# DLRM tower: a new order of tile products, layers and dense products on TensorE

**Profiler page.** How to read it: one execution, slowest core, us unless ns; L and a number is a source line. 1 busy time by engine, 2 the same in 40 slices (tenths; PEclk the granted TensorE clock), 3 DMA queues, 4 the chain that set the end, 5 groups by cost and what they waited for, 6 DMA issues and landing times.

```text
span 120.2 us, 2505 instructions
## 1 busy us (share of the span) xinstructions
PE 104.5 (87%) x1011; PEld 87.8 (73%) x1011; DVE 61.0 (51%) x117; ACT 47.5 (39%) x97; POOL 64.5 (54%) x71
## 2 busy tenths in 40 slices
PE   4999999999999999969688997997950299799993
PEld 4796667877878888859487995976940299499890
DVE  4299599997997999827124221032700002145221
ACT  4242907509609850056824623214650020444121
POOL 2777777767777777777777677776500000000000
PEclk9999999999999999999999999999999756999999
DMA  3799999999999321122233232121211000000000
GB/s 76 227 266 265 244 235 236 241 258 231 238 201 235 103 57 44 44 48 63 63 85 84 57 91 68 48 67 44 70 28 34 6 0 0 0 5 0 5 0 1
DMA packets 7779, 12.23 MB, mean 102 GB/s; under 512 B 2832, under 2 KB 3722, under 8 KB 7767
## 3 DMA queue, kind: packets, MB, share of 16 engines
q1 hardware_dynamic: 5699, 7.85, 27.4%
q0 software_dynamic: 2048, 4.20, 13.8%
q10 hardware_dynamic: 20, 0.02, 0.1%
HBM read 11.48 MB, written 0.00 MB: 96 GB/s over the span
## 4 chain that ended last, share of the span: by engine, by line
PE 71%; SPq 10%; ACT 6%; DVE 4%; DMA 3%; issue 2%; another core or an unknown queue 1%; POOL 0%; POOLq 0%
PE pair_ps L486 29%; PE id_ps L544 13%; SPq L235 10%; PE pair_ps L601 9%; PE turn_ps L514 5%; PE pair_ps L615 5%; DMA pairs<-gram 3%; PE id_ps L480 3%; ACT cols L364 3%; PE turn_ps L523 3%; DVE gram L197 2%; PE pair_ps L560 1%; PE pair_ps L623 1%; PE pair_ps L587 1%
## 5 line engine op out<-in xcount | busy, mean ns | idle before, releaser
L251 POOL DMA_INDIRECT rows<-tbl,index x64 | 63.7, 996 | 20.8 <-issue 19.2
L277 DVE TENSOR_SCALAR hot<-hot_id,row_no 125x1024 fp32r<-125x1024 f32 x40 | 28.6, 756 | 0.1
L486 PE MATMUL pair_ps<-hot,table_hi 125*128 125x512 f32 x80 | 26.0, 410 | 0.0
L486 PE MATMUL pair_ps<-hot,table_lo 125*128 125x512 f32 x80 | 24.7, 392 | 0.0
L544 PE MATMUL id_ps<-cols 128*64 128x52 f32 x512 | 17.3, 223 | 3.9 <-ACT cols L364 3.2
L197 DVE COPY gram<-id_ps 27x208 f32<-27x208 f32 x32 | 11.7, 364 | 16.9 <-PE id_ps L544 14.8
L601 PE MATMUL pair_ps<-pairs,w1p 126*128 126x128 f32 (+1 forms) x96 | 14.2, 315 | 6.8 <-DMA pairs<-gram 6.8
L544 PEld LDWEIGHTS id_ps<-cols 128*64 128x64 f32 x512 | 16.1, 138 | 5.6 <-ACT cols L364 4.1
L601 PEld LDWEIGHTS pair_ps<-pairs,w1p 126*128 126x128 f32 (+1 forms) x96 | 13.5, 226 | 7.3 <-DMA pairs<-gram 7.2
L486 PEld LDWEIGHTS pair_ps<-hot,table_hi 125*128 125x128 f32 x80 | 14.9, 195 | 4.9 <-issue 1.4
L486 PEld LDWEIGHTS pair_ps<-hot,table_lo 125*128 125x128 f32 x80 | 15.0, 188 | 3.2
(11 more groups left out here) (37 smaller groups left out, 57.0 us busy)
## 6 DMA issues: line engine op xcount, KB each, us to landing
table<-tbl SPq DMA_DIRECT2D x20, 224.0 KB
rows<-tbl,index POOLq DMA_INDIRECT x64, 5.8
w1p<-w_pairs SPq DMA_DIRECT2D x1, 756.0 KB
table<-tbl SPq DMA_DIRECT2D x20, 26.0 KB
w1d<-w_dense SPq DMA_DIRECT2D x1, 512.0 KB, 9.1
w2s<-w SPq DMA_DIRECT2D x1, 512.0 KB
dense_cols<-dense SPq DMA_DIRECT2D x1, 256.0 KB, 7.9
pairs<-gram SPq DMA_DIRECT2D x3, 39.0 KB
```

The lines of the kernel that those rows point to most:

```text
L251: pool.indirect_dma_start(rows[:, t, n, :], None, tables[f], bass.IndirectOffsetOnAxis(index[:, t, f:f + 1], 0)) \
L277: nc.vector.tensor_scalar(hot[:, n % NX, :], hot_id[:, p % 2, :], row_no[:, c:c + 1], None, ALU.is_equal).then_inc(hot_ready, 1)
L486: return nc.tensor.matmul(pair_ps[p % 2][:, n * B:(n + 1) * B], (table_hi[:, p % 2, n, c * D:(c + 1) * D], table_lo[:, p % 2, n, c * D:(c ...
```

**Old kernel.**

| what | value |
|---|---|
| time, median of 3 (lowest, highest) | 121.48 us (121.26, 123.11) |
| the profiled execution's own time | 122.02 us |
| its span in the trace | 120.2 us |
| PE busy, weight load | 104.5 us, 87.8 us |
| DVE, ACT, POOL busy | 61.0, 47.5, 64.5 us |
| PE busy from 90 to 95 us, granted clock | 0.00 us, 0.95 |
| PE busy from 95 to 100 us, granted clock | 4.75 us, 0.50 |
| granted clock in every 5 us from 0 to 90 us | 1.00 |
| share of the chain: PE, sync queue's issues, ACT, DVE, DMA | 71%, 10%, 6%, 4%, 3% |

**Computes.**

```python
e = jnp.stack([tbl_0[ids[:, 0]], ..., tbl_25[ids[:, 25]]], axis=1)      # (512, 26, 128)
combined = jnp.concatenate([dense[:, None, :], e], axis=1)              # (512, 27, 128)
inter = jnp.einsum('bnd,bmd->bnm', combined, combined)[:, TRIU_I, TRIU_J]  # 351 pairs
h = jnp.concatenate([dense, inter, dense], axis=1)                      # (512, 607)
h = jnp.maximum(h @ W_top1 + b_top1, 0.0)                               # 512
h = jnp.maximum(h @ W_top2 + b_top2, 0.0)                               # 256
y = h @ W_top3
```

**Patch.** On TensorE the order becomes: products of tile 0, one turn, dense products of tile 0, products of tile 1, two turns, layers of tile 0, two turns, dense products of tile 1, products of tile 2, layers of tile 1, three turns, dense products and layers of tile 2, one turn, dense products and products of tile 3, its pairs and layers. VectorE and ScalarE follow the new order. The first three groups of tile 1 are turned behind look-up pairs 3 and 4, and those of tile 0 behind pairs 1 to 3. `hot_row` and `pick_row` get 128 partitions, zero beyond the first ten, and the first warm-up has 3 products, not 5. Tile 3's `pairs_ps[2]` lies in another PSUM bank. Tiles 0 to 2 keep their transfers, as before (`ND = 3`).

```diff
-NWARM = (5, 6, 3)
+NWARM = (3, 6, 3)
+ND = 3
 NCOLD = len(COLD)
 SLOTS = [f + 1 for f in COLD] + [f + 1 for f in HOT] + [0]
 DENSE = NS - 1
 
 def first_turns(p):
 
-    return ((), (0,), (1,), (2,), (3,))[p]
+    return ((), ((0, 0),), ((0, 1), (0, 2)), ((0, 3), (1, 0)), ((1, 1), (1, 2)))[p]
 
 
 def run_columns(g):
...
-        hot_row = sb("hot_row", [NH, B], fp32r)
-        pick_row = sb("pick_row", [NH, NH, HP], fp32r)
+        hot_row = sb("hot_row", [P, B], fp32r)
+        pick_row = sb("pick_row", [P, NH, HP], fp32r)
         with ExitStack() as lookups:
             def lookup_sb(name, shape, dt=fp32):
                 return lookups.enter_context(nc.sbuf_tensor(name, shape, dt))
...
-        pairs_ps = [flat_ps, h2_ps, turn_ps[0]]
+        pairs_ps = [flat_ps, h2_ps, gram_ps[0]]
 
         ids_loaded = sem("ids_loaded")
         dense_loaded = sem("dense_loaded")
...
+            nc.vector.memset(hot_row[:].bitcast(fp32), 0.0).then_inc(rows_zeroed, 1)
             dve.wait_ge(ident_ready, 1)
-            nc.vector.tensor_copy(pick_row[:], ident[0:NH, 0:NH].unsqueeze(2).to_broadcast([NH, NH, HP])) \
+            nc.vector.tensor_copy(pick_row[:], ident[:, 0:NH].unsqueeze(2).to_broadcast([P, NH, HP])) \
                 .then_inc(ids_ready, 1)
             dve.wait_ge(hot_ids_loaded, 16)
-            nc.vector.tensor_copy(hot_row[:], hot_int[:]).then_inc(ids_ready, 1)
+            dve.wait_ge(rows_zeroed, 1)
+            nc.vector.tensor_copy(hot_row[0:NH, :], hot_int[:]).then_inc(ids_ready, 1)
             dve.wait_ge(ids_spread, 1)
             nc.vector.tensor_copy(hot_id[:, 0, B:2 * B], id_ps[0:HP, B:2 * B]).then_inc(first_ids_stored, 1)
             dve.wait_ge(row_ready, 1)
...
             pick_tile(0)
             pick_tile(1)
             store_layers(0)
+            pick_tile(2)
             store_layers(1)
-            pick_tile(2)
             store_layers(2)
             pick_tile(3)
-            store_pairs()
+            store_pairs(3)
             store_layers(3)
 
         @block.scalar
...
-                for g in first_turns(p):
-                    store_group(0, g)
+                for t, g in first_turns(p):
+                    store_group(t, g)
             pick_tile(0)
-            for g in range(4):
-                store_group(1, g)
+            store_group(1, 3)
             pick_tile(1)
             for g in range(2):
                 store_group(2, g)
-            store_layers(0)
+            store_h1(0)
+            store_h2(0)
+            store_y(0)
             store_group(2, 2)
-            store_layers(1)
             store_group(2, 3)
             pick_tile(2)
+            store_h1(1)
+            store_h2(1)
+            store_y(1)
             for g in range(3):
                 store_group(3, g)
-            store_layers(2)
+            store_h1(2)
+            store_h2(2)
+            store_y(2)
             store_group(3, 3)
             pick_tile(3)
-            store_flat()
-            store_layers(3)
+            store_flat(3)
+            store_h1(3)
+            store_h2(3)
+            store_y(3)
 
...
-                for g in first_turns(p):
-                    turn_group(0, g)
-            def layers(t):
+                for t, g in first_turns(p):
+                    turn_group(t, g)
+            def dense(t):
                 for half in range(2):
                     layer_1_dense(t, half)
-                if t == NT - 1:
-                    flatten()
-                    turn_pairs()
-                layer_1(t)
-                layer_2(t)
-                layer_3(t)
 
             multiply(0)
-            for g in range(4):
-                turn_group(1, g)
+            turn_group(1, 3)
+            dense(0)
             multiply(1)
             for g in range(2):
                 turn_group(2, g)
-            layers(0)
+            layer_1(0)
+            layer_2(0)
+            layer_3(0)
             turn_group(2, 2)
-            layers(1)
             turn_group(2, 3)
+            dense(1)
             multiply(2)
+            layer_1(1)
+            layer_2(1)
+            layer_3(1)
             for g in range(3):
                 turn_group(3, g)
-            layers(2)
+            dense(2)
+            layer_1(2)
+            layer_2(2)
+            layer_3(2)
             turn_group(3, 3)
+            dense(3)
             multiply(3)
-            layers(3)
+            flatten(3)
+            turn_pairs(3)
+            layer_1(3)
+            layer_2(3)
+            layer_3(3)
 
...
```

More of the change, by code:

```diff
@@ L148, in dlrm_tower @@
         row_ready = sem("row_ready")
+        rows_zeroed = sem("rows_zeroed")
         pad_zeroed = sem("pad_zeroed")
@@ L170, in dlrm_tower @@
         pairs_stored = sem("pairs_stored")
-        pairs_loaded = [sem(f"pairs_loaded{n}") for n in range(NT - 1)]
+        pairs_loaded = [sem(f"pairs_loaded{n}") for n in range(ND)]
         h1_summed = sem("h1_summed")
@@ L227, in _ @@
             sp.dma_start(w2s[:], w2.rearrange("(k p) o -> p k o", p=P)).then_inc(weights_loaded, 16)
-            for t in range(NT - 1):
+            for t in range(ND):
                 sp.wait_ge(picked_v, (t + 1) * NQ)
@@ L323, in pick_tile, with store_pairs @@
                     pick_blocks(nc.vector.tensor_copy, t, q, (0, 1)).then_inc(picked_v, 1)
-            def store_pairs():
-                dve.wait_ge(flat_turned, 1)
+            def store_pairs(t):
+                n = t - ND
+                dve.wait_ge(flat_turned, 2 * n + 1)
                 nc.vector.tensor_copy(flat[:, 0:PC], flat_ps[:, 0:PC]).then_inc(flat_stored_v, 1)
-                dve.wait_ge(h1_summed, 2 * (NT - 2))
+                dve.wait_ge(h1_summed, 2 * (t - 1))
                 for c in range(NC):
-                    dve.wait_ge(pairs_turned, c + 1)
-                    nc.vector.tensor_copy(pairs[1][:, c, :], pairs_ps[c][0:PC, 0:P]) \
-                        .then_inc(pairs_stored, 1)
+                    dve.wait_ge(pairs_turned, NC * n + c + 1)
+                    nc.vector.tensor_copy(pairs[t % 2][:, c, :], pairs_ps[c][0:PC, 0:P]).then_inc(pairs_stored, 1)
             def store_layers(t):
@@ L398, in round_pair, with store_flat @@
                         round_quarter(p, h, n)
-            def store_flat():
-                act.wait_ge(flat_turned, 2)
+            def store_flat(t):
+                act.wait_ge(flat_turned, 2 * (t - ND) + 2)
                 nc.scalar.copy(flat[:, PC:NC * PC], h2_ps[:, 0:(NC - 1) * PC]).then_inc(flat_stored_a, 1)
@@ L410, in pick_tile @@
                     pick_blocks(nc.scalar.copy, t, q, (2, 3)).then_inc(picked_a, 1)
[L412 to L415, removed]
             def store_h1(t):
@@ L533, in multiply @@
                 pe.wait_ge(pad_zeroed, t + 1)
+                if t > ND:
+                    pe.wait_ge(pairs_stored, (t - ND) * NC)
                 for q in range(NQ):
@@ L546, in multiply, with flatten @@
                     last.then_inc(multiplied, 1)
[L548 to L553, removed]
+            def flatten(t):
+                pe.wait_ge(picked_v, (t + 1) * NQ)
+                pe.wait_ge(picked_a, (t + 1) * NQ)
+                pe.wait_ge(h2_stored_v, t)
+                pe.wait_ge(y_stored, t)
                 for c in range(NC):
@@ L560, in flatten @@
                             last = nc.tensor.transpose((flat_ps if c == 0 else h2_ps)[:, at:at + JTOPS[g]],
-                                                       gram[(NT - 1) % 2][0:JTOPS[g], j - 1, :],
+                                                       gram[t % 2][0:JTOPS[g], j - 1, :],
                                                        ident[0:JTOPS[g], 0:JTOPS[g]])
@@ L564, in flatten, with turn_pairs @@
                         last.then_inc(flat_turned, 1)
-            def turn_pairs():
-                pe.wait_ge(flat_stored_v, 1)
+            def turn_pairs(t):
+                n = t - ND
+                pe.wait_ge(flat_stored_v, n + 1)
                 for c in range(NC):
                     if c == 1:
-                        pe.wait_ge(flat_stored_a, 1)
+                        pe.wait_ge(flat_stored_a, n + 1)
                     nc.tensor.transpose(pairs_ps[c][0:PC, 0:P], flat[:, c * PC:(c + 1) * PC], ident[:]) \
@@ L593, in layer_1 @@
                     pe.wait_ge(weights_loaded, 5 * 16)
-                if t < NT - 1:
+                if t < ND:
                     pe.wait_ge(pairs_loaded[t], 16 * NRUN)
@@ L597, in layer_1 @@
                     for c in range(NC):
-                        if t == NT - 1 and half == 0:
-                            pe.wait_ge(pairs_stored, c + 1)
+                        if t >= ND and half == 0:
+                            pe.wait_ge(pairs_stored, (t - ND) * NC + c + 1)
                         for k in range(KH * half, KH * half + KH):
```

**After the run.** Run time went down by 10.0%.

The changed kernel takes 110.23 us (median of 4, 109.05 to 111.41) beside 121.8 us of the kernel before on the same chip: ratio 0.8996, 95% interval 0.8891 to 0.9101. The profiled execution took 109.76 us, its span is 108.0 us.

The account below looks back on a forecast made before the run. TensorE was taken to bound the kernel from the look-ups on. Gains of 5.5, 2.5, 0.8 and 2.3 us sum to 11.1; with 0.3 for the warm-up and 1 given back, 10.4 remain: 111.1 us, range 108.5 to 114.

Parts of the forecast that it names:

- Main cause: Ahead of tile 2's layer 1: tile 1's layers, 5.6 us, cover the 6.0 us wait for pairs; 5.5 us go.
- The clock should hold: In layer 1 of tile 2: its 24 products no longer run at the fallen clock, 2.5 us more gained.
- Small waits: Tile products' 3.2 us wait for ACT's column copies, filled by dense products for 2.3; 0.8 us ahead of tile 1's layer 1 goes.
- A shorter start: At the start: a shorter warm-up may give 0.3 us; turns moved under the look-ups counted only as moved work.
- Tile 0's pairs: Ahead of tile 0's layer 1: pairs arrive near 65.7 us, an earlier TensorE waits, an estimated 1 us given back.

**Why the prediction was right, and where its sum was not.**

The forecast was 111.1 us, faster by 10.4; measured were 110.23 us and 11.6.

- Main cause, right: in the kernel before tile 2's products ended just ahead of their pairs' transfers, TensorE stood still for 6.0 us and came back at half its clock (0.50). The change puts tile 1's layers, 5.6 us, into that stretch. The kernel before with this reorder alone took 112.03 us against 122.15, 10.1 us less; the changed kernel with it alone undone took 116.81 us, 6.6 more. In the changed kernel layer 1 of tile 2 has no wait for pairs and takes 2.84 us where it took 5.49.
- The clock should hold, 2.5 us: right for tile 2, incomplete for the rest. It fell in tile 3's layer 1 instead, 4.56 us against 2.94, and gave 1.6 us back. Ahead of that TensorE had been idle 0.84 us, which the moved dense products had covered before, and then made 26 small transposes. With tile 3's dense products put back behind its tile products one execution of four kept its clock, the other three did not (mean 0.984), and the median, 109.76 us, was within half a microsecond; that this move brings the fall is not shown, and what brings it stays open.
- Small waits, right and slightly low: those of the tile products for the column copies went from 3.2 us to none, 2.3 were counted. The 0.8 us wait ahead of tile 1's layer 1 went too.
- A shorter start, the term that was mis-sized: 0.3 us were forecast, for the warm-up; tile 0's products start 2.55 us earlier, although three more groups of turns stand before them. It is the products that spread the ids for the look-ups, now over 128 rows and not ten, to which the sum gave nothing: with the ids back on ten rows and the shorter warm-up kept, tile 0's products started at 52.98 us (50.11 in the changed kernel, 52.66 before) and the kernel took 111.94 us, 1.7 more. The shorter warm-up by itself shows 0.15 us there, by the start of the second group of look-up products (9.84 us against 9.99 before); no run took it back with the ids on 128 rows.
- Tile 0's pairs were to hold TensorE up for 1 us: 2.28 us measured, since TensorE came there earlier still.
- Not foreseen: gathers. TensorE now reaches tile 3's third group before its rows and waits 1.72 us (2.92 in another run, whose gathers began 1.3 us later). With four gathers left out and tile 3's dense products put back the wait was gone, and tile 2's transfers came in last, 0.65 us behind TensorE, 109.24 us in all. So of what the parts of the change beside the reorder gain, little is left at the end. Set against the profiled execution of the kernel before with the reorder alone, the changed kernel begins layer 1 of tile 1 4.6 us earlier (74.55 against 79.17), layer 1 of tile 2 3.3 us earlier (84.30 against 87.57) and ends 1.7 us earlier (108.0 against 109.7): the stretch with the wait for gathered rows costs 1.4 us of it, the last layer's clock 1.6.

The mis-sized terms largely cancel. More than forecast came at the start (2.2 us) and from tile 1's products, 4.1 us to the turns behind them where they took 5.6 with short stops between (no run was aimed at those stops); less came for the gathers (1.7), the last layer's clock (1.6) and the wait at tile 0 (1.3). The main term put the time into the range; that it came within a microsecond owes something to luck: gathers and the last layer's clock stood in no term.

**What to carry to other kernels.**

Where a transfer stands between two steps of one tile, put a whole step of another tile, as long as the transfer, into the stretch: here 5.6 us of layers took away 6 us of idleness and 2.6 us of half clock behind it, in one move. Then look at once for what comes in next: the gathered rows came 1.72 us after TensorE, and with four gathers left out the transfers came 0.65 us after it, so 4.6 us gained on TensorE ahead of them were 3.3 us behind them. Before pricing a change that leaves the work as it is at nothing, as with the ids over ten rows or 128, look at the distances between starts around the odd instruction out, not at its own duration.

**What the runs showed of the hardware.**

- A pair of products over 10 rows (those that spread the ids) among products over 125 spaced the starts around it 0.56 and 0.65 us apart where 128 rows gave 0.45 and 0.47; the same 512 columns ran in both. The Trainium skill says under "TensorEngine Tiling (Array Packing)", Key Properties, that changing the tiling mode drains TensorE. The trace agrees in that time is lost at the change of rows, but no run here shows which mode ten rows run in.
- At the start, with ten rows, six warm-up products some 9 us in still took 1.30 us; with 128 rows they took 0.83 a microsecond earlier, and with ten rows and two more warm-up products ahead, in the kernel before, 0.83 at 9.40 us. The granted clock reads 1.00 through all three, so it does not tell them apart, and the cause is not shown.
- The granted clock can fall with little idleness: from 1.00 to 0.50 behind 0.84 us of idle and 26 small transposes in the changed kernel, and behind a 2.23 us wait in one run where a like one of 2.28 us left it at 1.00 in another. The Trainium skill, "TensorE: Matmul & The Clock Gate", What's actually happening, has the lower clock as the default that activity releases; the trace agrees, 0.50 after 6.0 us idle in the kernel before, 1.00 again from 102 us on with layers 1 and 2 running since 95.25, except at the start of the span, where it reads 1.00 ahead of TensorE's first product at 1.62 us. A fall cost 1.6 us in the last layer 1, 1.9 between whole executions (107.73 us with none, 109.63 and 109.65 at the mean clock of one), but the falls are not all of the spread: three executions of the changed kernel at one mean clock, 0.984, took 109.05, 109.76 and 110.71 us.
